# Two 64-row pieces of the maximum pass at once on the two halves of TensorE's array

**Profiler page.** The page is one execution under the profiler, slowest core; times in us unless marked ns, Lnnn a source line. Parts: engine busy times, 40 slices in busy tenths (PEclk is TensorE's granted clock), DMA queues, the critical chain, the costliest instruction groups (busy, mean ns, idle before and its releaser), DMA issues.

```text
span 1721.0 us, 29297 instructions
## 1 busy us (share of the span) xinstructions
PE 1485.9 (86%) x8521; PEld 686.7 (40%) x8522; DVE 1259.4 (73%) x2865; ACT 939.4 (55%) x1851; POOL 440.4 (26%) x304
## 2 busy tenths in 40 slices
PE   6757566789999999999639568999999999889998
PEld 3222122332334443443338432434434433356665
DVE  7699999678888888885282258888888888044444
ACT  3743323253777777777613251877777777641221
POOL 6479979321101011010135450000110101100000
PEclk9888999976999999999859865999999999979999
DMA  3112212041211112110073243111121111000001
GB/s 79 40 49 84 75 62 87 0 121 34 57 44 42 46 38 56 42 42 15 32 218 63 52 100 82 37 50 43 42 56 42 42 42 29 1 19 19 19 18 34
DMA packets 64436, 88.42 MB, mean 51 GB/s; under 512 B 13656, under 2 KB 47648, under 8 KB 64224
## 3 DMA queue, kind: packets, MB, share of 16 engines
q1 hardware_dynamic: 62320, 83.37, 17.1%
q0 software_dynamic: 2048, 4.20, 1.8%
HBM read 74.36 MB, written 13.17 MB: 51 GB/s over the span
## 4 chain that ended last, share of the span: by engine, by line
PE 70%; DVE 19%; ACT 6%; POOL 2%; issue 2%; DMA 1%; DVEq 0%; SPq 0%; POOLq 0%; ACTq 0%
PE psum_a L1157 17%; PE psum_a L1138 16%; PE psum_b L1126 13%; DVE arena L589 6%; DVE arena L556 4%; PE psum_a L1920 4%; PE psum_b L1920 4%; PE psum_b L1929 2%; ACT psum_a L480 2%; POOL arena L1672 2%; PE psum_a L1929 2%; PE psum_a L1141 2%; DVE extra L1406 2%; PE psum_a L309 2%; ACT arena L1315 1%
## 5 line engine op out<-in xcount | busy, mean ns | idle before, releaser
L1315 ACT ACTIVATE arena<-psum_a 128x512 f32<-128x512 f32 (+3 forms) x1280 | 594.2, 538 | 139.0 <-PE psum_a L1138 72.8
L1406 DVE TENSOR_REDUCE extra<-psum_b 128x1 f32<-128x512 f32 x768 | 487.5, 683 | 56.3 <-PE psum_b L1126 51.3
L1138 PE MATMUL psum_a<-arena 75*128 75x512 bf16 (+3 forms) x1280 | 418.0, 354 | 3.3 <-ACT arena L1315 2.1
L1126 PE MATMUL psum_b<-arena 72*128 72x512 bf16 (+2 forms) x1234 | 400.4, 362 | 3.3 <-DVE extra L1406 2.3
L1157 PE MATMUL psum_a<-arena,extra 128*32 128x512 f32 (+5 forms) x2944 | 313.4, 509 | 1.8 <-ACT arena L1315 1.4
L1403 DVE CUSTOM_DVE_ANT_0 extra<-psum_b,mask_q 128x128 bf16<-128x128 f32 (+3 forms) x512 | 225.0, 486 | 44.6 <-PE psum_b L1126 28.8
L1138 PEld LDWEIGHTS psum_a<-arena 75*128 75x128 bf16 x1280 | 119.3, 98 | 281.5 <-ACT arena L1315 206.6
L1002 POOL TENSOR_TENSOR arena<-arena 128x512 f32<-128x512 f32 x64 | 81.4, 1272 | 400.3 <-ACT arena L1306 269.5
L294 POOL TENSOR_TENSOR arena<-arena,extra 128x1024 f32<-128x1024 f32 x48 | 170.7, 3570 | 41.4 <-DVE arena L589 29.2
L1126 PEld LDWEIGHTS psum_b<-arena 72*128 72x128 bf16 x1234 | 114.5, 99 | 105.0 <-DVE extra L1406 13.9
L1157 PEld LDWEIGHTS psum_a<-arena,extra 128*32 128x32 f32 x2944 | 82.3, 108 | 120.1 <-ACT arena L1315 52.2
(11 more groups left out here) (321 smaller groups left out, 1734.2 us busy)
## 6 DMA issues: line engine op xcount, KB each, us to landing
arena<-q_parts SPq DMA_DIRECT2D x186, 96.0 KB
arena<-k_parts SPq DMA_DIRECT2D x186, 96.0 KB
extra<-c_rows SPq DMA_DIRECT2D x32, 512.0 KB, 3.6
arena<-in_L_ffn_fc_w_dram SPq DMA_DIRECT2D x32, 256.0 KB, 5.4
k_parts<-arena SPq DMA_DIRECT2D x40, 128.0 KB, 2.4
q_parts<-arena SPq DMA_DIRECT2D x24, 128.0 KB, 2.4
arena<-in_L_ffn_w_dram SPq DMA_DIRECT2D x24, 128.0 KB, 2.2
expert_outputs<-arena SPq DMA_DIRECT2D x16, 128.0 KB, 1.8
```

Of the source, the lines that this page charges most:

```text
L1126: m = e.matmul(ps[:, at:at + width], s.mq[0:ROWS, b, i * P:(i + 1) * P], s.mk[0:ROWS, b, c * CW:c * CW + width], start=True, stop=True)
L1138: m = e.matmul(score_bank(p)[:, at:at + width], s.ek[0:ROWS + 3, b, j * P:(j + 1) * P], s.eq[0:ROWS + 3, b, (c + 1) * CW - width:(c + 1) * ...
L1315: m = e.activation(probabilities(s, b, kind, quad, k, width), score_bank(p)[:, at:at + width], ACT.Exp)
L1406: m = e.tensor_reduce(s.mpart[:, i, c:c + 1], ps[:, at:at + length], AX.X, ALU.max)
```

**Old kernel.**

| | before |
|---|---|
| time, median of 3 runs (lowest to highest) | 1723.74 us (1720.43 to 1726.5) |
| the profiled execution, span | 1721.0 us |
| PE busy | 1485.9 us (86%) |
| DVE busy | 1259.4 us (73%) |
| ACT busy | 939.4 us (55%) |
| POOL busy | 440.4 us (26%) |
| score products (L1138), 1280 matmuls | 418.0 us busy |
| maximum products (L1126), 1234 matmuls | 400.4 us busy |
| context products (L1157), 2944 instructions | 313.4 us busy |
| plain maximum reads (L1406), 768 | 487.5 us busy |
| masked maximum reads (L1403), 512 | 225.0 us busy |
| exponentials (L1315), 1280 | 594.2 us busy |

**Computes.**

```python
scores = jnp.einsum('bhqd,bhkd->bhqk', q, k)
scores = jnp.where(causal, scores, neg)
attn = jax.nn.softmax(scores, axis=-1)
ctx = jnp.einsum('bhqk,bhkd->bhqd', attn, v)
```

**Change tried.** The maximum pass drops one of its nine products of parts (third part of q with third part of k), which leaves 64 rows. Those rows are stored twice, on partitions 0 to 63 and 64 to 127. Two neighbouring pieces of the pass form a pair ("burst"): the first uses the lower 64 rows, the second the upper 64, each writing its own bank. TensorE waits until both banks are free before either piece. The order is changed as well: a pair is put behind a context set when the pass has fallen behind VectorE's even share, and elsewhere only when the whole pair is already due. The score pass keeps its 72 + 3 rows. The pieces made ahead of the heads' loop (`early_piece`, `FIRST_RING`) use the lower copy alone. A head's loads for the pass become 12 transfers of 128 rows instead of 6 of 72. Neither the number of banks nor VectorE's reads change.

```diff
+COPIES, TILE_ROWS = 2, 8 * HD
+MAX_ROWS = COPIES * TILE_ROWS
+MAX_PARTS = ((2, 0, 1, 2, 0, 1, 0, 1), (0, 1, 2, 1, 2, 0, 0, 1))
...
+            groups = []
+            for x in queue:
+                if x[0] == "max" and groups and groups[-1][0][0] == "max" and len(groups[-1]) < COPIES:
+                    groups[-1].append(x)
+                else:
+                    groups.append([x])
...
+            slots = NSC if early else 3 * NSC // 5
+            order, done = [], 0
             for t in range(NSC):
                 p = t + LOOK
                 if p < NSC or scores:
                     order.append(("scores", p % NSC, p // NSC))
-                while queue and done < total * (t + 1) / (NSC if early else 3 * NSC // 5):
-                    done += vector_time(queue[0])
-                    order.append(queue.pop(0))
                 if turns and t == SUM_SLOT:
                     order.append(("sum", 0, 0))
                 if turns and t == TURN_SLOT:
                     order.append(("turn", 0, 0))
                 for n in range(NS_H):
                     if SET_SLOT[n] == t:
                         order.append(("context", n, 0))
-            return order + queue
+                behind_context = t in SET_SLOT
+                due = total * (t + 1) / slots
+                while groups and (done < due if behind_context else done + group_time(groups[0]) < due or groups[0][0][0] == "maxrow"):
+                    group = groups.pop(0)
+                    done += group_time(group)
+                    order += [group[0]] if group[0][0] != "max" else [("burst", [(n, ahead) for _, n, ahead in group], 0)]
...
-            def ring_piece(h, b, n, x):
...
+            def max_piece_of(b, n, k, copy):
+
+                rows = slice(TILE_ROWS * copy, TILE_ROWS * (copy + 1))
+                for i, c, width, at in MAX_PIECES[k][0]:
+                    m = e.matmul(ring(n)[:, at:at + width], s.mq[rows, b, i * P:(i + 1) * P], s.mk[rows, b, c * CW:c * CW + width],
+                                 start=True, stop=True)
                 m.then_inc(s.ring_filled, 1)
...
+                    elif what == "burst":
+                        if (0, 2) in k:
+                            e.wait_ge(s.m_loaded[b], MAX_LOADS * (pair + 1 + b))
+                        ring_wait(first_piece(kind, pair, b) + idx + len(k) - 1)
+                        for copy, (n, after) in enumerate(k):
+                            max_piece_of((b + after) % 2, phase(kind, b) + idx + copy, n, copy)
+                        idx += len(k)
```

More of the change, by code:

```diff
@@ L73, in program @@
         sum_groups = sb("sum_groups", [P, 32])
-        spread_rows = sb("spread_rows", [HD, 2, 3, 9 * HD], BF16)
+        spread_rows = sb("spread_rows", [HD, 2, 3, MAX_ROWS], BF16)
         w_in_o = sb("w_in_o", [P, 2 * DI])
@@ L258, in constants_pool @@
             e.wait_ge(consts_zeroed, 9)
-            blocks = spread_rows[:, :, :, :].rearrange("p w i (r j d) -> p w i r j d", r=3, d=HD)
             for w in range(2):
[L261 to L264, removed]
+                for r in range(COPIES):
+                    for j, i in enumerate(MAX_PARTS[w]):
+                        e.tensor_copy(spread_rows[:, w, i, r * TILE_ROWS + j * HD:r * TILE_ROWS + (j + 1) * HD],
+                                      ident_bf[0:HD, 0:HD]).then_inc(consts_ready, 1)
+        SPREADS = 13 + 16 * COPIES
         IDENT_READY, PAD_READY, CONSTS = 1, 2, 13
@@ L646, in vector_time @@
                 return 200
-            order = []
             queue = [("max", n, 1) for n in range(AHEAD_MAX, NMAX)] if maxima else []
@@ L652, in step_order, with group_time @@
                 queue.insert(min(found + 2, len(queue)), ("maxrow", 0, 1))
-            total = sum(vector_time(x) for x in queue)
-            done = 0
+            groups = []
[4 more added lines that the diff above has]
+                    groups.append([x])
+            def group_time(group):
+                return sum(vector_time(x) for x in group)
+            total = sum(group_time(group) for group in groups)
+            slots = NSC if early else 3 * NSC // 5
+            order, done = [], 0
             for t in range(NSC):
@@ L668, in step_order @@
                         order.append(("context", n, 0))
-            return order + queue
-        def ring_of(order):
-            return [x for x in order if x[0] in ("max", "maxrow", "sum", "turn")]
+                behind_context = t in SET_SLOT
[4 more added lines that the diff above has]
+                    order += [group[0]] if group[0][0] != "max" else [("burst", [(n, ahead) for _, n, ahead in group], 0)]
+            assert not groups
+            return order
+        def ring_of(order):
+            ring = []
+            for what, k, ahead in order:
+                if what == "burst":
+                    ring += [("max", n, after) for n, after in k]
+                elif what in ("maxrow", "sum", "turn"):
+                    ring.append((what, k, ahead))
+            return ring
         PAIRS = NH // 2
@@ L929, in ones_column @@
             return b * (HD + 1) + HD
+        Q_ORDER = (2, 0, 1)
+        MAX_LOADS = 6 * COPIES * 16
         def att_sync(e, s):
@@ L935, in att_sync @@
                 e.wait_ge(s.qk_split, c + 1)
-                for i in range(3):
-                    e.dma_start(s.q_dram[:, i, :, cols], s.parts[:, 0, i, cols]).then_inc(s.parts_stored, 16)
+                for i, part in enumerate(Q_ORDER):
+                    e.dma_start(s.q_dram[:, i, :, cols], s.parts[:, 0, part, cols]).then_inc(s.parts_stored, 16)
                 for i in range(5):
@@ L941, in att_sync, with load, load_max @@
             e.wait_ge(s.pool_set, 1)
-            def load(q, k, h, b, done):
+            def load(h, b):
                 for r in range(3):
[L945 to L948, removed]
+                    e.dma_start(s.eq[24 * r:24 * r + 24, b, :],
+                                s.q_dram[bass.ds(h, 1), 0:3, :, :].rearrange("a i d t -> (a i d) t")).then_inc(s.e_loaded[b], 16)
+                    e.dma_start(s.ek[24 * r:24 * r + 24, b, :],
+                                s.k_dram[bass.ds(h, 1), r:r + 3, :, :].rearrange("a i d t -> (a i d) t")).then_inc(s.e_loaded[b], 16)
+            def load_max(h, b):
+                for r in range(COPIES):
+                    for j in range(3):
+                        rows = slice(TILE_ROWS * r + 3 * HD * j, min(TILE_ROWS * r + 3 * HD * (j + 1), TILE_ROWS * (r + 1)))
+                        e.dma_start(s.mq[rows, b, :],
+                                    s.q_dram[bass.ds(h, 1), j // 2:3, :, :].rearrange("a i d t -> (a i d) t")).then_inc(s.m_loaded[b], 16)
+                        e.dma_start(s.mk[rows, b, :],
+                                    s.k_dram[bass.ds(h, 1), j + j // 2:j + 3, :, :].rearrange("a i d t -> (a i d) t")).then_inc(s.m_loaded[b], 16)
             def maxrow(h, b):
@@ L954, in maxrow, with step @@
                 e.dma_start(s.eq[ROWS:ROWS + 3, b, :], s.m_dram[b, :, :].rearrange("(i t) p -> i (t p)", i=3)).then_inc(s.maxrow_loaded[b], 16)
-            def step(h, b, load_max=True):
+            def step(h, b, load_with_max=True):
                 e.wait_ge(s.context_done, NS_H * (h + 1))
-                load(s.eq, s.ek, h + 1, 1 - b, s.e_loaded[1 - b])
+                load(h + 1, 1 - b)
                 maxrow(h + 1, 1 - b)
-                if load_max:
-                    load(s.mq, s.mk, h + 3, 1 - b, s.m_loaded[1 - b])
-            load(s.mq, s.mk, 1, 1, s.m_loaded[1])
+                if load_with_max:
+                    load_max(h + 3, 1 - b)
+            load_max(1, 1)
             e.wait_ge(rows_made, 2 * NC * (s.L + 1))
-            load(s.eq, s.ek, 0, 0, s.e_loaded[0])
+            load(0, 0)
             maxrow(0, 0)
-            load(s.mq, s.mk, 2, 0, s.m_loaded[0])
+            load_max(2, 0)
             with e.Fori(0, NH // 2 - 2) as i:
@@ L972, in att_sync @@
             for h in range(NH - 4, NH - 1):
-                step(h, h % 2, load_max=h + 3 < NH)
+                step(h, h % 2, load_with_max=h + 3 < NH)
         def att_pool(e, s):
@@ L1048, in early_piece @@
                 if kind == "rows":
-                    spread(early_bank(at)[0:ROWS, :], k, c).then_inc(early_filled, 1)
+                    spread(early_bank(at)[0:MAX_ROWS, :], k, c).then_inc(early_filled, 1)
                 else:
@@ L1052, in early_piece @@
                     for i, c, width, place in MAX_PIECES[k][0]:
-                        m = e.matmul(early_bank(at)[:, place:place + width], s.mq[0:ROWS, 0, i * P:(i + 1) * P],
-                                     s.mk[0:ROWS, 0, c * CW:c * CW + width], start=True, stop=True)
+                        m = e.matmul(early_bank(at)[:, place:place + width], s.mq[0:TILE_ROWS, 0, i * P:(i + 1) * P],
+                                     s.mk[0:TILE_ROWS, 0, c * CW:c * CW + width], start=True, stop=True)
                     m.then_inc(early_filled, 1)
```

(27 more changed lines are left out.)

**Effect.** New time over old: 1.0056, so slower.

The changed kernel takes 1731.37 us (median of 5 runs, 1729.45 to 1735.93), the kernel before 1721.74 us beside it (median of 5): a ratio of 1.0056, 95% interval 1.0036 to 1.0076. It is slower by about 10 us, by little but clear of the noise. The profiled executions differ by 6.7 us (1721.0 and 1727.7).

The account below looks back on a forecast made before the run. TensorE was taken to bound the loop. Per head, 3.2 us (VectorE's limit on the 3.7 saved) less 1.5 to 2 for changes and 0.8 for waits left about 0.9, 27 us over 30 heads: 1697 us, range 1645 to 1752.

Parts of the forecast that it names:

- way to a slower kernel: Heads' loop: pairs wait for two banks and hold scores; 2.5 us of waits a head, near 1748 us; slower 0.30.
- What bounds the loop: Heads' loop: TensorE sets the pace at 26.7 us a head; VectorE needs 23.5 and ScalarE 20.5.
- The halves run at once and save 3.7 us a head: A head's 34 maximum pieces take 7.5 us; both halves at once save 3.7, of which VectorE allows only 3.2.
- Changes between the array's tilings: Between whole-array and part-array products on TensorE: 0.1 to 0.15 us a change, 1.5 to 2 us a head.
- Waits for exponentials and banks: TensorE in the loop: scores in a row outrun ScalarE's three banks, pairs need ring banks; 0.8 us a head allowed.
- Four plain reads of VectorE: Ring banks in the loop: two pairs in a row need all four, put at 2.5 us of VectorE's reads.
- About 0.9 us a head remains as a gain: Heads' loop: what is left after changes and waits, 0.9 us a head, 27 us over 30 heads.
- The dearer loads: A head's loads for the maximum pass: claimed to hide under a whole head; no time was added for them.

**Why the prediction was wrong.**

The forecast was 1697 us and most likely faster; the time is 1731 us and slower. Its way to a slower kernel was TensorE's waits, 2.5 us a head of them, with pairs waiting for two banks. The waits came, 1.8 us a head, but nearly all of them for exponentials: only 0.3 us stood ahead of pairs.

- **What bounds the loop** (TensorE, with VectorE at 23.5 and ScalarE at 20.5 us of a head's 26.7): right for the kernel before. With VectorE's reads and ScalarE's exponentials cut to 128 columns there, a head still took 26.66 us against 26.74.
- **The halves run at once and save 3.7 us a head** (34 pieces at 0.22 us become 17 pairs at 0.22 us): the halves do run at once, but the saving is 3.3 us. Four pieces held TensorE for 0.53 us with the change behind them, and for 0.87 us one after the other. Over the loop the maximum products occupied 4.0 us a head instead of 7.3, and 4.0 us also where the other engines' work was cut short and no piece waited. The product that turns the row of maxima stands behind 19 of the pieces, so one on each side of it finds no partner: a head has 16 pairs and two single pieces, 18 times 0.22 us and not 17.
- **Changes between the array's tilings** (from products over the whole array to products on a part of it, or back) **cost 1.5 to 2 us a head**: right. A change took 0.10 us. There were 20 a head before (into and out of each of ten contexts) and 38 after (context to pair, pair to score and score to context ten times, and two at each of four further places with pairs or single pieces): 18 more, 1.8 us. The changes around the sum products are left out, as they are the same in both. The Trainium skill says in TensorEngine Tiling (Array Packing), Key Properties, that changing the tiling mode drains TensorE; this trace agrees, with a gap of 0.10 us at each change; the 72-row pieces between the scores, which need no change, show at most 0.01 us.
- **Waits for exponentials and banks, allowed 0.8 us a head**: this is the step that failed. They are at least 1.57 us a head, the difference between the changed kernel and the same kernel with both engines' work cut short (26.91 and 25.34 us), and 1.8 us summed over the trace: 1.6 ahead of scores, 0.3 ahead of maximum pieces. Short exponentials alone recovered 0.92 us, short maximum reads alone 0.30 us. The mechanism was named, scores in a row that outrun three banks; its size was not worked out and came out at more than twice the 0.8. (Four plain reads of VectorE are 2.7 us, 4 times 0.683, and not the 2.5 given; the sum does not use it.)
- **About 0.9 us a head remains as a gain**: it came out as a loss of 0.17 us. Of the 1.1 us between the two, 1.0 is the waits and 0.4 the smaller saving; the changes, taken at 2.0 in that sum, give 0.2 back, and the rest is small steps between products of unlike shapes that went away.

The main cause of the outcome is the new order of the work, in which the maximum pieces no longer stand between the scores. With that order alone, the pieces one after the other as before, the kernel took 1779.38 us, 3.3% more than before, and a head 28.26 us instead of 26.74; the waits for exponentials, 1.6 us a head by the trace, account for that. Putting the halves to work on that order gave 1.35 us a head back (28.26 to 26.91), which is what TensorE's stream had become shorter by, all changes counted (1.32 us, 26.66 to 25.34, with the other engines' work cut short). The two do not quite cancel: +1.52 - 1.35 is +0.17 us a head, 5 us over 32 heads. The profiled executions differ by 6.7 us, the medians by 10; the three longest of the changed kernel's five executions had a granted clock of 0.905 to 0.908, the two shortest (1729.45, the profiled one, and 1729.81 us) 0.911 and 0.912. Why is open.

The mechanism is in the timeline. Before, maximum pieces lay between the scores, so a score came every 0.44 us, near ScalarE's pace of 0.5 us, and TensorE did useful work meanwhile. After, four scores stand together, at 0.22 us. Three banks are full after 0.66 us, the fourth score waits 0.4 us, the context waits behind it, and then ScalarE runs dry, for 0.87 us at the place shown, during the context, the pairs and the first score behind them. The old pieces were filling time that ScalarE needed anyway. The same page of the Trainium skill, Performance Considerations, PSUM Bottleneck, warns that tiling speeds up TensorE but not the emptying of PSUM; that agrees here: an exponential took 0.54 us in the mean before and after.

Neither of the two placements that were tried keeps the gain. With the pairs spread between the scores again, as the single pieces were before, the waits between scores vanished (0.1 us a head), but a head then had 51 changes at 0.10 us, 31 more than before, which take 3.0 us of the 3.3; another 0.5 us a head went to waits for two free banks of the ring, and the kernel took 1725.41 us, 0.3% more than the kernel before beside it. Gathering the pairs behind contexts saves changes and makes waits for exponentials; spreading them does the reverse. Another placement, or one more bank, was not tried.

The dearer loads (27% of the DMA engines instead of 16%) are not a cause: they are the same in the changed kernel with the other engines' work cut short, where a head took 25.34 us and TensorE was busy without a break.

**What to carry to other kernels.**

Before work on the engine that sets the pace is made shorter or moved, ask what it was filling: pieces between two products that feed another engine's few banks also pace that engine, and gathering them elsewhere turns them into waits. Price the new order by itself, apart from the faster product. Count the changes of tiling on both sides: at 0.10 us each, and two for every pair set among whole-array products, a pair that saves 0.22 us keeps almost nothing unless several pairs follow each other.

**What the runs showed of the hardware.**

- Two bf16 products of 64 rows on the two halves of the array, into different banks, cost the time of one: 0.22 us for 512 columns, at a granted clock of 1.00. The two start within 0.01 us of each other. Two such pairs in a row also take 0.22 us each (0.44 us, and 0.09 us for the change behind them).
- A change of tiling costs 0.10 us into or out of the 64-row tiling and likewise into or out of the 32-column tiling of the contexts. From the context straight to the 64-row pairs is one change, not two.
- Cutting VectorE's reads and ScalarE's exponentials of the kernel before to 128 columns gained 27.6 us with a steady head nearly the same (26.74 and 26.66 us). The profiled executions of the two differ by 21.8 us: 11.5 us lie in the stretches ahead of the first score products of the two attentions (3.9 and 7.7), and 10.2 us between the first and the last score product, mostly in the last heads.
